# Dealing out the by-query score products of a fused two-layer attention kernel by a build-time model of bank times

## The edit

The order in which TensorE meets by-query and by-key products is now worked out by a function that follows the times at which banks come free. At most one by-query product stands in front of each by-key product (more only where a turn is due), and others may stand behind all by-key products of a pair of steps. Each mask follows its own product, except that two crossed products in a row are followed by their two masks.

```diff
--- before.py
+++ after.py
...
@@ -460,6 +460,8 @@
 PROBS = 6
 TURN_AFTER = 4
 MARGIN = 8 * CH
+LATENCY, MASK, CHANGE = 300, 90, 350
+MOST, CALM, PATIENCE = 1, 200, 0
 
 
 def attend(nc, tag, q, k, v, att, sums, mask=None, scan=None):
...
@@ -504,24 +506,76 @@
 
     size = [sum(x[5] for x in units_of(hf)) for hf in range(NCH)]
     LEAD = max(size) + MARGIN
-    first, done = 0, 0
-    while done < size[0] + MARGIN:
-        done += weight[first]
-        first += 1
-    ahead, at, cols = [], first, 0
-    for u in range(HQ * N):
-        cols += steps[u // HQ % NP][3]
-        ramp = size[0] + MARGIN + (LEAD - MARGIN) * cols / size[0]
-        mine = []
-        while at < len(order) and done < min(cols + LEAD, ramp):
-            mine.append(at)
-            done += weight[at]
+    def crosses(i):
+        if not causal or order[i][1] == "turn":
+            return False
+        half, h, t, c, k0, w = order[i]
+        return k0 <= (half % NCH * HT + t) * P < k0 + w
+
+    def half_of(g):
+        return g // NP * NCH + steps[g % NP][0]
+
+    def product(w):
+        return max(65, 20 + w * 107 // 256)
+
+    def spread(w):
+        return w * 421 // 256
+
+    def drained(w):
+        return 90 + w
+
+    def deal():
+        now = vector = scalar = 0
+        s_empty, t_empty = [0] * len(order), []
+        before, behind = [], []
+        at, lead = 0, 0
+
+        def unit(i):
+            nonlocal now, vector
+            w = weight[i] or P
+            now = max(now, s_empty[i - SBANKS] if i >= SBANKS else 0) + product(w) + (MASK if crosses(i) else 0)
+            vector = max(vector, now + LATENCY) + drained(w)
+            s_empty[i] = vector + 50
+
+        def patient(i, most):
+            return i < len(order) and max(s_empty[i - SBANKS], now) - now <= most
+
+        while lead < size[0] + MARGIN:
+            unit(at)
+            lead += weight[at]
             at += 1
-        ahead.append(mine)
-    assert at == len(order)
-    for half in range(HALVES):
-        u = HQ * (half // NCH * NP + first_of_half[half % NCH])
-        assert turn_at[half] < first + sum(map(len, ahead[:u + 1]))
+        first = at
+        for pair in range(-1, N // 2):
+            for u in range(2 * HQ * (pair + 1), min(2 * HQ * (pair + 2), HQ * N)):
+                w = steps[u // HQ % NP][3]
+                lead -= w
+                due = turn_at[half_of(min(u // HQ + 1, N - 1))]
+                mine = []
+                while at < len(order) and (at <= due or lead < LEAD and len(mine) < MOST and patient(at, CALM)):
+                    unit(at)
+                    lead += weight[at]
+                    mine.append(at)
+                    at += 1
+                before.append(mine)
+                now = max(now, t_empty[u - TBANKS] if u >= TBANKS else 0) + product(w)
+                scalar = max(scalar, now + LATENCY) + drained(w)
+                t_empty.append(scalar + 50)
+            mine = []
+            while at < len(order) and lead < LEAD and patient(at, PATIENCE):
+                unit(at)
+                lead += weight[at]
+                mine.append(at)
+                at += 1
+            behind.append(mine)
+            if pair >= 0:
+                now += CHANGE + sum(spread(steps[g % NP][3]) for g in (2 * pair, 2 * pair + 1))
+            if pair >= 1:
+                now += spread(steps[2 * (pair - 1) % NP][3])
+        behind[-1] += range(at, len(order))
+        return first, before, behind
+
+    first, ahead, behind = deal()
+    assert first + sum(map(len, ahead)) + sum(map(len, behind)) == len(order)
 
     with ExitStack() as ctx:
         m = Places(nc, ctx, tag)
...
@@ -854,11 +899,11 @@
                 if not held:
                     last.then_inc(s_ready, 1)
 
-            def mask_query(i, ready=1):
+            def mask_query(i):
                 half, h, t, c, k0, w = order[i]
                 row = half % NCH * HT + t
                 add_mask(s_bank[:, i % SBANKS, row * P - k0:(row + 1) * P - k0], identb[:, :], above[:, :]
-                         ).then_inc(s_ready, ready)
+                         ).then_inc(s_ready, 1)
 
             def by_key(g, h, masked):
                 n, (hf, j, q0, w) = g // NP, steps[g % NP]
...
@@ -902,34 +947,30 @@
                                             start=j == 0, stop=True, skip_group_check=True)
                 last.then_inc(summed, 1)
 
-            def scores(us, masked):
-                units = [i for u in us for i in ahead[u]]
-                if any(order[i][1] == "turn" for i in units) or len(units) > SBANKS:
-                    groups = [([i], []) for i in units] + [([], us)]
-                else:
-                    groups = [(units, us)]
-                for units, us in groups:
-                    marked = [i for i in units if crosses(i)]
-                    plain = [i for i in units if marked and i > marked[0] and not crosses(i)]
-                    for x in range(max(len(units), len(us))):
-                        for i in units[x:x + 1]:
-                            by_query(i, masked, held=i in marked + plain)
-                        for u in us[x:x + 1]:
-                            by_key(u // HQ, u % HQ, masked)
-                    for i in marked:
-                        mask_query(i, 1 + len(plain) if i == marked[-1] else 1)
+            def units(which, masked):
+                which = list(which)
+                while which:
+                    two = which[:2] if crosses(which[0]) and crosses(which[1 if which[1:] else 0]) else which[:1]
+                    for i in two:
+                        by_query(i, masked, held=crosses(i))
+                    for i in two:
+                        if crosses(i):
+                            mask_query(i)
+                    which = which[len(two):]
+
+            def scores(pair, masked):
+                for u in range(2 * HQ * pair, min(2 * HQ * (pair + 1), HQ * N)):
+                    units(ahead[u], masked)
+                    by_key(u // HQ, u % HQ, masked)
+                units(behind[pair], masked)
 
             def program(masked):
-                for i in range(first):
-                    by_query(i, masked, held=crosses(i))
-                    if crosses(i):
-                        mask_query(i)
+                units(range(first), masked)
                 pe.wait_ge(row_ready, 1)
-                for u in range(0, 2 * HQ, 2):
-                    scores((u, u + 1), masked)
+                scores(0, masked)
                 for pair in range(N // 2):
-                    for u in range(2 * HQ * (pair + 1), min(2 * HQ * (pair + 2), HQ * N), 2):
-                        scores((u, u + 1), masked)
+                    if pair + 1 < N // 2:
+                        scores(pair + 1, masked)
                     values(2 * pair)
                     values(2 * pair + 1)
                     if pair:
```

More of the change, by code:

```diff
@@ L581, in attend @@
         block = m.block()
-        def half_of(g):
-            return g // NP * NCH + steps[g % NP][0]
         def ends_half(g):
@@ L594, in diagonals @@
             return sum(diagonal(x) for x in range(NP)) * (g // NP) + sum(diagonal(x) for x in range(g % NP + 1))
[L596 to L600, removed]
         def starts_half(g):
```

## The program it belongs to

```python
Q, K, V = (heads(a @ W.T + b) for a, W, b in ((x, Wq, bq), (ctx, Wk, bk), (ctx, Wv, bv)))
scores = jnp.einsum('bhqd,bhkd->bhqk', Q, K) / D_HEAD ** 0.5
scores = jnp.where(causal, scores, -1e9)                 # first layer only
att = jnp.einsum('bhqk,bhkd->bhqd', softmax(scores), V)
h = layer_norm(unheads(att) + x, ln_g, ln_b)
x1 = gelu(h @ W1.T + b1) @ W2.T + b2 + h
q, k = rope(heads(x1 @ q_w + q_b)), rope(heads(ctx @ k_w))
v = heads(ctx @ v_w + v_b)
att = jnp.einsum('bhnm,bhmd->bhnd', softmax(where(mask, -inf, q k^T * SCALE)), v)
out = unheads(att) @ proj_w + proj_b + x1
```

## Baseline

| what | before |
|---|---|
| time, median of 3 | 3426.84 us (3424.1 to 3428.99) |
| the profiled execution's own time, its span | 3428.42 us, 3426.8 us |
| mean granted TensorE clock | 0.935 |
| TensorE busy (matmul, weight load) | 3017.3 us (88%), 1957.8 us (57%) |
| VectorE, ScalarE, GpSimd busy | 1901.6, 1331.6, 1561.3 us |
| by-query products (L850) | 1792, 781.6 us busy |
| by-key products (L871) | 1792, 660.1 us busy |
| row maxima on VectorE (L799) | 1792, 635.1 + 471.7 us busy |

### One profiled run, no edit

One profiled execution on the slowest core, in us unless ns is written; L12 is line 12 of the kernel. 1 busy time (PEld: TensorE's weight loads), 2 busy tenths in 40 slices (PEclk: granted clock), 3 DMA queues, 4 the chain that ended last, 5 costly groups with the idle time before them and its releaser, 6 DMA issues. The chain is left out here.

```text
span 3426.8 us, 43494 instructions
## 1 busy us (share of the span) xinstructions
PE 3017.3 (88%) x15712; PEld 1957.8 (57%) x15712; DVE 1901.6 (55%) x3013; ACT 1331.6 (39%) x2357; POOL 1561.3 (46%) x704
## 2 busy tenths in 40 slices
PE   4999988999999953999999996748999999999957
PEld 3888865454455423888878785634444444444436
DVE  6565646555555526434434442866666666666523
ACT  1222213555555531222222222223666666666611
POOL 3223232554455542211222223536776876866655
PEclk8999997999999976999999998877999999999979
DMA  6565654444434223111111112546242424232059
GB/s 203 178 219 176 230 157 103 107 112 112 106 100 100 63 72 104 50 44 37 43 49 44 50 44 86 169 162 151 54 96 66 96 53 107 55 92 55 20 168 294
DMA packets 237151, 362.17 MB, mean 106 GB/s; under 512 B 19762, under 2 KB 127795, under 8 KB 236979
## 3 DMA queue, kind: packets, MB, share of 16 engines
q1 hardware_dynamic: 207346, 273.76, 29.0%
q0 software_dynamic: 19904, 68.73, 6.5%
q10 hardware_dynamic: 9728, 17.31, 1.4%
HBM read 240.71 MB, written 118.49 MB: 105 GB/s over the span
## 5 line engine op out<-in xcount | busy, mean ns | idle before, releaser
L768 ACT ACTIVATE att_probs<-att_t_bank 128x512 f32<-128x512 f32 (+3 forms) x1792 | 868.5, 558 | 608.2 <-PE att_t_bank L871 597.2
L723 POOL TENSOR_TENSOR att_probs<-att_probs 128x2048 f32<-128x2048 f32 (+1 forms) x224 | 885.3, 3953 | 458.5 <-PE att_acc L889 457.4
L850 PE MATMUL att_s_bank<-att_ks,att_qs 96*128 96x512 f32 (+3 forms) x1792 | 781.6, 448 | 116.0 <-DMA att_ks<-scratch_k1l 42.4
L799 DVE TENSOR_REDUCE att_row_max<-att_s_bank 128x1 f32<-128x512 f32 (+3 forms) x1024 | 635.1, 632 | 432.5 <-PE att_s_bank L850 314.4
L871 PE MATMUL att_t_bank<-att_qs,att_ks 97*128 97x512 f32 (+3 forms) x1792 | 660.1, 391 | 12.1 <-DMA att_qs<-att_neg_max 7.3
L850 PEld LDWEIGHTS att_s_bank<-att_ks,att_qs 96*128 96x128 f32 x1792 | 353.1, 197 | 501.3 <-issue 189.3
L799 DVE TENSOR_REDUCE att_unit_max<-att_s_bank 128x1 f32<-128x512 f32 (+3 forms) x768 | 471.7, 614 | 161.8 <-PE att_s_bank L830 157.3
L889 PE MATMUL att_acc<-att_probs,att_vs 128*32 128x512 f32 (+3 forms) x3584 | 402.3, 569 | 0.0
L871 PEld LDWEIGHTS att_t_bank<-att_qs,att_ks 97*128 97x128 f32 x1792 | 342.3, 194 | 81.0 <-ACT att_probs L768 38.3
L1247 DVE CAST ffn_g_hi<-ffn_gelu 128x512 fp32r<-128x512 f32 x128 | 85.3, 666 | 356.0 <-ACT ffn_gelu L1160 355.6
L1160 ACT ACTIVATE ffn_gelu<-ffn_hid,ffn_b 128x512 f32<-128x512 f32 x128 | 88.2, 689 | 420.3 <-PE ffn_hid L1280 420.2
(11 more groups left out here) (142 smaller groups left out, 4128.3 us busy)
## 6 DMA issues: line engine op xcount, KB each, us to landing
scratch_v<-proj_full SPq DMA_DIRECT2D x64, 256.0 KB
att_qs<-scratch_q0h SPq DMA_DIRECT2D x64, 256.0 KB, 6.6
att_ks<-scratch_k0h SPq DMA_DIRECT2D x32, 512.0 KB, 8.8
att_vs<-scratch_v SPq DMA_DIRECT2D x32, 512.0 KB, 4.7
scratch_att<-att_att_sb ACTq DMA_DIRECT2D x64, 256.0 KB, 3.4
att_qs<-scratch_q1h SPq DMA_DIRECT2D x64, 256.0 KB, 8.0
att_ks<-scratch_k1h SPq DMA_DIRECT2D x32, 512.0 KB, 10.1
q_raw<-scratch_x POOLq DMA_DIRECT2D x10, 1024.0 KB, 9.6
```

Source lines behind the costliest of these rows:

```text
L723: nc.gpsimd.tensor_tensor(to, to, probs[:, (g + 1) % PROBS, :, 0:w2], ALU.add).then_inc(added, 1)
L768: nc.scalar.activation(probs[:, g % PROBS, h, 0:w], t_bank[:, u % TBANKS, 0:w], ACT.Exp, scale=SCALE).then_inc(exps, 1)
L799: nc.vector.tensor_reduce(to[:, half % 2, h * HT + t:h * HT + t + 1], s_bank[:, i % SBANKS, 0:w], AX.X, ALU.max).then_inc(s_free, 1)
L850: last = nc.tensor.matmul(to[:, 0:w], qs[0:ROWS, n % RING, hf, h, t * P:(t + 1) * P], ks[0:ROWS, n % RING, h, k0:k0 + w], start=True, stop ...
```

## Expected

It took TensorE to bound both attention stages, with slack only in the causal one. Bank waits minus 21 us, clock minus 7, masks plus 5 and second attention minus 2 summed to minus 25: 3,402 us, range 3,376 to 3,424.

## Timing with the edit

New time over old: 1.0197, so slower.

| | before | after |
|---|---|---|
| time, median | 3427.91 us (3424.1 to 3432.1, 4 runs) | 3496.62 us (3487.58 to 3501.27, 4 runs) |
| ratio, 95% interval | | 1.0197 (1.0171 to 1.0223) |
| the profiled execution's own time, its span | 3428.42 us, 3426.8 us | 3487.58 us, 3486.0 us |
| mean granted TensorE clock | 0.935 | 0.916 |

The kernel became slower by 2.0%. The change did not act alike on the two attention stages. The first one became shorter by more than was forecast, the second much longer.

A forecast was written before the change was run, and what follows sets the result against it.

The forecast's parts named there:

- The step that failed first: Second attention: no causal masks and only 2.26 us of TensorE idle in 200, so minus 2 us.
- put down at minus 23 us: Causal attention: minus 21 us from bank waits, minus 7 us from clock, plus 5 us from masks at once.
- the bank waits: Causal attention: TensorE's 38.5 us of waits for VectorE to free by-query banks; somewhat over half to go, minus 21 us.
- Masks at once: Causal attention: masks cost little, but pairs of masks grouped before are split more often; plus 5 us.
- The prediction's own way to a slowdown: Waits move to ScalarE's three banks; 512 masks cost 40 us against 20 gained, ending at 3,447 us; slower overall 0.07.
- the clock there: Causal attention: denser TensorE is granted a third of the missing 3% clock over 700 us, minus 7 us.

## Review

### Why the prediction was wrong

It forecast 3,402 us (3,376 to 3,424) with 0.80 for faster, and the kernel took 3,496.6 us. Its two main steps failed, in opposite directions, and the one that it put at next to nothing decided the sign.

**The step that failed first: the second attention was put down at minus 2 us**, because it has no masks and TensorE idled there only 2.26 us in 200. It lost 146 us between its first and its last turn (the transposition of the finished maxima of a half, 512 queries of four heads). This is the main cause of the measured outcome: the change moves the last by-query product of each half from in front of values and totals to behind them. The small merge of row maxima on VectorE that follows that product now falls into GpSimd's addition of probabilities, which those values start. The merge takes 2.65 us where it took 0.17, ends 0.03 to 0.04 us behind GpSimd's addition of 4.6 us, and TensorE waits 2.4 us for a bank at each half; behind that its granted clock is 0.50 for some 6 us. Nearly half of the second attention's loss is that wait (31 halves at 2.4 us are 74 us, where such waits came to 7.6 us before); the rest, about 80 us or 2.6 us a half, fits with 6 us at half the clock, in which work of 3 us gets done. This division is read from rows; no run took the clock apart from the wait. The proof comes from three sides. With the merge alone turned into a reduction of one input, nothing else moved, the kernel took 3311.5 us, 185 us less. With the form of the merge untouched, and a lead one product longer in the second attention alone, which moves the merge back in front of the addition, it took 3327.3 us. And the old kernel with that lead one product shorter, which moves its merge into the addition, took 3591.7 us, 160 us more than the 3432.1 that it took unchanged beside it. The step asked what the change removes from a stage's idle time, and not what else is timed by the order that it rewrites. VectorE was 69% busy in that stage and TensorE's waits for it came to 6.4 us in 800, and an instruction of 0.17 us on it was not looked at.

The Trainium skill's page "SBUF — State Buffer", section "SBUF: two separate sides", says that VectorE and GpSimd share one pair of SBUF ports as an exclusive lock, taken by a VectorE operation with two SBUF inputs where GpSimd's operation reads SBUF, and held for a whole instruction. The trace agrees: the two-input merge ended at 2621.65 us and GpSimd's addition at 2621.62, while a one-input merge at the same place ran in 0.19 us beside it. The runs show the two forms of the merge; that the number of inputs makes the difference, and not the kind of operation, is the page's statement and was not tested apart.

**The causal attention was put down at minus 23 us and won 88 between its first and last turn.** The mechanism was right, its size was not. The mis-sized term is the bank waits: they were read as 38.5 us, as TensorE's own waits. A matmul's record lasts 0.40 us where the next can start after 0.23, so a wait shorter than the difference is inside busy time and in no wait of TensorE's. The weight loads show it. Their waits for a by-query bank, 600 to 1100 us, before and after (total us, times, longest):

```profile
PEld att_s_bank L850 <- DVE att_row_max L799: 52.5, 129, 1.1
...
PEld att_s_bank L850 <- DVE att_unit_max L799: 22.9, 45, 0.8
...
PEld att_t_bank L871 <- ACT att_probs L768: 10.7, 44, 0.3
```

```profile
PEld att_s_bank L895 <- DVE att_row_max L844: 31.4, 52, 1.7
...
PEld att_s_bank L895 <- DVE att_neg_max L838: 10.9, 13, 0.8
```

Before, 75.4 us went there in 500 us of the causal attention, twice what TensorE's own list gave for the same stretch (33.1 us), and another 10.7 us at ScalarE's banks, which are not in the list after. A quad took about 44.6 us before and 38.5 after (means of 12 quads, from merge to merge), so these waits cost up to 6.7 us a quad before and, from 42.3 us in the same stretch, 3.25 us after. The difference, 3.5 us, is somewhat over half of the 6.1 us by which a quad became shorter. That the rest is clock (0.96 to 0.98) and shorter gaps ahead of weight loads is read from rows and was not tested. Nor are all such waits slack: in the second attention the weight loads waited just as much for by-query banks, 113.8 us in 800 us before and 88.2 us in 600 us with the new order and the one-input merge, and that stage became no shorter.

The Trainium skill's page "Perfetto Trace Analysis", section "Identifying the Most-Contended Engine", says that matmul busy time is a bad measure of the distance from the limit since matmuls are pipelined, and that the share of peak arithmetic done and the weight loads' busy share are to be used instead. The trace agrees on the first: TensorE looked 93% busy in the causal attention, and with the new order and the one-input merge the stage was still shortened by a sixth (690.8 to 572.4 us between its turns). The weight loads' busy share would not have told the two stages apart here: before, it was 50% in the causal attention and 47% in the second, which had nothing to win from the new order (887.4 and 886.7 us).

**Masks at once, each directly behind its own product, were put down at plus 5 us.** Wrong in sign: with them alone in the old kernel it took 3413.1 us against 3432.1, a gain of about 18 us by the ratio 0.9947, and that although its causal merges lost more to GpSimd (1.45 us each and not 0.70).

**The prediction's own way to a slowdown was waits that move to ScalarE's banks, and 40 us of longer masks.** Neither happened. TensorE waited 1.4 us for ScalarE in the second attention, as before, and masks gained. A forecast of slower on that ground would have been right by luck.

**What held:** waits for by-query banks in the causal attention fell by over half (33.1 to 15.8 us in 500 us), and the clock there rose from 0.96 to 0.98, and to 1.00 once the collision was out. Without the collision in either kernel the new order is worth 116 us.

### What to carry to other kernels

When a change rewrites the order of one engine, list the small instructions of other engines that hang on that order, and check what runs on GpSimd at the time at which each will now come; on VectorE, an operation of two SBUF inputs beside a long GpSimd operation is the pair to look for, and a one-input form of it (both operands side by side, one reduction) takes the place out of the question. A schedule that works by such luck of place is fragile: here one product more or less of lead moved a kernel by 160 to 170 us. And read the waits of the weight loads as well as those of the matmuls, for a short wait hides inside a pipelined matmul's record; but they only bound a stage's slack: of two stages with like waits here, one became shorter by a sixth and the other not at all.

### What the runs showed of the hardware that was not expected

- A VectorE tensor_tensor of 128 x 16 elements took 0.17 us alone and 2.65 us beside a GpSimd tensor_tensor of 4.6 us, ending with it; a VectorE tensor_reduce of 128 x 32 elements took 0.19 us in the same place. The reductions from PSUM (0.68 us) were not slowed by GpSimd either.
- A single wait of 2.43 us, with TensorE busy on both sides of it, was followed by about 6 us at a granted clock of 0.50. In the second attention the clock of a long stretch went from 1.00 to 0.91 by one such wait every 33 us.
